# Causal attention of the last stage as one block: four heads at a time, six of the projection chunks between the units

### What is the reference?

```python
def _L1_ffn_ref(x, w_qkv, w_o, g1, b1, wg, w1, bb1, w2, bb2, g2, b2):
    qkv = x @ w_qkv                       # x is the layer-normed input
    q, k, v = jnp.split(qkv, 3, axis=-1)
    q, k, v = (to_heads(q), to_heads(k), to_heads(v))
    scores = jnp.einsum('bhqd,bhkd->bhqk', q, k) / jnp.sqrt(jnp.float32(hd))
    causal = jnp.tril(jnp.ones((s, s), bool))
    scores = jnp.where(causal, scores, jnp.finfo(scores.dtype).min)
    attn = jax.nn.softmax(scores, axis=-1)
    o = jnp.einsum('bhqk,bhkd->bhqd', attn, v)
    o = o.transpose(0, 2, 1, 3).reshape(b, s, d) @ w_o
    h = layernorm(x + o, g1, b1)
    ...
```

### What does the change do?

Both functions become one, `causal_attention`, in one block.

- The units are ordered by chunk c (four heads), then row tile m, then head g in the chunk. A group of four heads is finished before the next begins.
- The chunks are projected in the order of `CHUNKS`. The first six (q0, k0, v0, q1, k1, v1) come ahead of the units, alternating between banks 7 and 6. The other six go between the units: `PIECES_FROM` gives the step in which the first of a chunk's four matmuls is issued, the others follow one a step. These use bank 7, and a chunk's first matmul waits until the chunk before it has left the bank (`chunk_taken`). Bank 6 is now the only bank for values.
- q and k are split by chunk: ScalarE writes the high part straight from PSUM (`take`), VectorE the low part as PSUM minus high part (`split`). Both stand in the units' steps, one and two steps after the chunk's last matmul. There are two buffers for q and two for k.
- The stacks have two slots of one chunk each. 20 transfers a chunk go on SP, four (the low row of k) on GpSimd, 64 KB each. For chunks 2 and 3 they wait until the scores of the chunk that held the slot are done. TensorE waits for the stack at the first unit of a chunk (`wait_for_stack`).
- A finished chunk of heads is copied to `xnT` by ScalarE; the first one goes to `att_first` since `xnT` is still read by projections, and GpSimd copies it over later.
- SP clears old semaphores ahead of the stack transfers.

The diff, cut to its core:

```diff
+VALUE_BANK, PIECE_BANK = 6, 7
+CHUNKS = ["q0", "k0", "v0", "q1", "k1", "v1", "v2", "v3", "q2", "k2", "q3", "k3"]
+FRONT = 6
+PIECES_FROM = {"v2": 0, "v3": 5, "q2": 10, "k2": 16, "q3": 22, "k3": 28}
+def causal_attention(k, ctx, xn, loads):
...
-                for n in range(2):
-                    e.wait_ge(s_lo, n + 1)
-                    for r, lo in enumerate(((0, 1, 0), (0, 0, 1))[n]):
-                        for g in range(4):
-                            e.dma_start(stack[n][r * DH:(r + 1) * DH, g, :, :].bitcast(F32),
-                                        part[lo][g * DH:(g + 1) * DH, :, :].bitcast(F32)).then_inc(s_stack, 16)
-                    e.wait_ge(s_stack, 12 * 16 * (n + 1))
-                k.clear_old(e)
...
-                for n, dst in enumerate((qT, kT)):
-                    e.wait_ge(s_qkcp, DT * (n + 1))
-                    if n > 0:
-                        e.wait_ge(s_stack, 12 * 16)
-                    e.tensor_copy(part[0][:], dst[:]).then_inc(s_hi, 1)
-                    e.wait_ge(s_hi, n + 1)
-                    e.tensor_tensor(part[1][:], dst[:], part[0][:].bitcast(F32), ALU.subtract).then_inc(s_lo, 1)
...
+    stack = {kind: k.sbuf(ctx, f"{kind}_stack", [QROWS, 2, NG, T], F32R) for kind in "qk"}
...
-    todo = [(i, h) for i in range(TT) for h in range(H)]
+    units = [(c, m, g) for c in range(DT) for m in range(TT) for g in range(NG)]
...
+    def chunk_bank(name):
+        at = CHUNKS.index(name)
+        return (PIECE_BANK, VALUE_BANK)[at % 2] if at < FRONT else PIECE_BANK
+    def chunk_taken(name):
+        return (s_free, of_v.index(name) + 1) if name[0] == "v" else (s_clo, of_qk.index(name) + 1)
+    def bank_before(name):
+        return next((c for c in reversed(CHUNKS[:CHUNKS.index(name)]) if chunk_bank(c) == chunk_bank(name)), None)
+    def wait_for_stack(e, c):
+        e.wait_ge(s_stack[c % 2], 5 * NG * 16 * (c // 2 + 1))
+        e.wait_ge(s_klow[c % 2], NG * 16 * (c // 2 + 1))
+    def finished(n, after):
+        return [name for name, first in PIECES_FROM.items() if first + DT - 1 + after == n]
+    def stack_rows(e, kind, c, rows, done):
+        e.wait_ge(s_clo, of_qk.index(f"{kind}{c}") + 1)
+        if c >= 2:
+            e.wait_ge(s_score, NG * TT * (c - 1))
+        for r in rows:
+            lo = {"q": (0, 1, 0), "k": (0, 0, 1)}[kind][r]
+            for g in range(NG):
+                e.dma_start(stack[kind][r * DH:(r + 1) * DH, c % 2, g, :].bitcast(F32),
+                            part[kind, c % 2][lo][g * DH:(g + 1) * DH, :].bitcast(F32)).then_inc(done[c % 2], 16)
...
             k.clear_old(e)
+            for c in range(DT):
+                stack_rows(e, "q", c, (0, 1, 2), s_stack)
+                stack_rows(e, "k", c, (0, 1), s_stack)
+            for b in range(2):
+                e.wait_ge(s_stack[b], 5 * NG * 16 * 2)
...
+            for c in range(DT):
+                stack_rows(e, "k", c, (2,), s_klow)
+            e.wait_ge(s_cmm, len(CHUNKS))
+            e.wait_ge(s_att, 1)
+            e.tensor_copy(k.xnT[:, 0, :], att0[:]).then_inc(s_moved, 1)
...
+            def piece(name, d):
+                kind, m = name[0], int(name[1])
+                if d == 0 and bank_before(name) is not None:
+                    e.wait_ge(*chunk_taken(bank_before(name)))
+                rows = slice(m * P, (m + 1) * P)
+                if kind == "v":
+                    lhsT, rhs = k.xnT[:, d, rows], w[:, d, 2 * D:]
+                else:
+                    first = "qk".index(kind) * D + m * P
+                    lhsT, rhs = w[:, d, first:first + P], k.xnT[:, d, :]
+                ins = e.matmul(k.bank(chunk_bank(name)), lhsT, rhs, start=d == 0, stop=d == DT - 1)
+                if d == DT - 1:
+                    ins.then_inc(s_cmm, 1)
...
+                if m == 0 and g == 0:
+                    wait_for_stack(e, c)
...
+                e.wait_ge(s_free, m + 1)
+                if m == 0 and c == 0:
+                    e.wait_ge(*chunk_taken(CHUNKS[FRONT - 1]))
+                if m == 0 and c > 0:
+                    e.wait_ge(s_att, c)
...
+            norm.pe_turn(e, xn)
+            e.wait_ge(norm.s_xT, DT)
+            e.wait_ge(s_w, 16)
+            for name in CHUNKS[:FRONT]:
+                for d in range(DT):
+                    piece(name, d)
             for n in range(N + 5):
                 if n < N:
                     scores(n)
                 if 3 <= n <= N + 2:
                     turn(n - 3)
+                for name, first in PIECES_FROM.items():
+                    if first <= n < first + DT:
+                        piece(name, n - first)
                 if n >= 5 and (n - 5) % NG == NG - 1:
                     values(n - 5 - (NG - 1))
...
+            def take(name):
+                kind, m = name[0], int(name[1])
+                e.wait_ge(s_cmm, CHUNKS.index(name) + 1)
+                if kind == "v":
+                    e.activation(v[:, m, :], k.bank(chunk_bank(name)), ACT.Copy).then_inc(s_free, 1)
+                    return
+                if m >= 2:
+                    wait_for_stack(e, m - 2)
+                e.activation(part[kind, m % 2][0][:], k.bank(chunk_bank(name)), ACT.Copy).then_inc(s_chi, 1)
+            norm.act_root(e)
+            for name in CHUNKS[:FRONT]:
+                take(name)
+            for n in range(N + 5):
+                if n < N:
+                    c, m, g = units[n]
+                    h = NG * c + g
+                    s, t1 = s_sb[n % NS][:, 0:(m + 1) * P], top[:, m, h:h + 1]
+                    e.wait_ge(s_top, 2 * n + 2)
+                    e.activation(s, s, ACT.Exp, scale=scale, bias=t1, accum_out=den[:, m, h:h + 1]).then_inc(s_exp, 1)
+                for name in finished(n, 1):
+                    take(name)
...
+                if n >= 5 and (n - 5) % (NG * TT) == NG * TT - 1:
+                    c = (n - 5) // (NG * TT)
+                    e.wait_ge(s_val, TT * (c + 1))
+                    if c == 1:
+                        e.wait_ge(s_cmm, len(CHUNKS))
+                    e.activation(k.xnT[:, c, :] if c else att0[:], k.bank(VALUE_BANK), ACT.Copy).then_inc(s_att, 1)
...
+            def split(name):
+                kind, m = name[0], int(name[1])
+                if kind == "v":
+                    return
+                hi, lo = part[kind, m % 2]
+                e.wait_ge(s_chi, of_qk.index(name) + 1)
+                e.tensor_tensor(lo[:], k.bank(chunk_bank(name)), hi[:].bitcast(F32), ALU.subtract).then_inc(s_clo, 1)
...
+                for name in finished(n, 2):
+                    split(name)
...
```

More of the change, by code:

```diff
@@ L3044, in causal_heads @@
-def causal_heads(k, ctx, v, stack, causal):
-    nc = k.nc
+VALUE_BANK, PIECE_BANK = 6, 7
[3 more added lines that the diff above has]
+def causal_attention(k, ctx, xn, loads):
+    nc, i = k.nc, k.i
+    w = k.sbuf(ctx, "w_qkv", [P, DT, 3 * D], F32)
+    v = k.sbuf(ctx, "v", [P, TT, D], F32)
+    part = {(kind, b): [k.sbuf(ctx, f"{kind}_{n}", [P, T], F32R) for n in ("hi", "lo")] for kind in "qk" for b in range(2)}
+    stack = {kind: k.sbuf(ctx, f"{kind}_stack", [QROWS, 2, NG, T], F32R) for kind in "qk"}
+    causal = k.sbuf(ctx, "causal", [P, (TT - 1) * P + T], F32)
@@ L3047, in causal_heads @@
     s_sb = [k.sbuf(ctx, "s", [P, T], F32) for _ in range(NS)]
     pT = [k.sbuf(ctx, "probT", [P, TT, P], F32) for _ in range(NB)]
+    att0 = k.sbuf(ctx, "att_first", [P, T], F32)
     top = k.sbuf(ctx, "top", [P, TT, H], F32)
     den = k.sbuf(ctx, "den", [P, TT, H], F32)
+    norm = Norm(k, ctx)
+    s_w, s_causal = k.sem("s_ffnw"), k.sem("s_causal")
+    s_cmm, s_chi, s_clo, s_free = k.sem("s_chunk_mm"), k.sem("s_chunk_hi"), k.sem("s_chunk_lo"), k.sem("s_v_copied")
+    s_stack, s_klow = [[k.sem(f"s_{n}") for _ in range(2)] for n in ("stack", "k_stack_low")]
@@ L3069, in scores @@
             def scores(n):
-                i, h = todo[n]
-                width = (i + 1) * P
+                c, m, g = units[n]
+                width = (m + 1) * P
+                if m == 0 and g == 0:
+                    wait_for_stack(e, c)
                 if n >= 3:
                     e.wait_ge(s_top, 2 * (n - 3) + 1)
-                e.matmul(k.bank(n % 3)[:, 0:width], stack[0][:, h % 4, h // 4, i * P:(i + 1) * P],
-                         stack[1][:, h % 4, h // 4, 0:width], start=True, stop=True).then_inc(s_score, 1)
+                e.matmul(k.bank(n % 3)[:, 0:width], stack["q"][:, c % 2, g, m * P:(m + 1) * P],
+                         stack["k"][:, c % 2, g, 0:width], start=True, stop=True).then_inc(s_score, 1)
@@ L3081, in turn @@
                     e.wait_ge(*copied(n - 3))
-                for m in range(i + 1):
-                    ins = e.transpose(k.bank(3 + n % 3)[:, m * P:(m + 1) * P], s_sb[n % NS][:, m * P:(m + 1) * P],
+                for a in range(m + 1):
+                    ins = e.transpose(k.bank(3 + n % 3)[:, a * P:(a + 1) * P], s_sb[n % NS][:, a * P:(a + 1) * P],
```

(10 more changed lines are left out.)

141 lines of the change are left out of this document (44 added, 97 removed).

### What does the profiler show before the change?

One profiled execution on the slowest core, in us unless ns is written; L12 is line 12 of the kernel. 1 busy time (PEld: TensorE's weight loads), 2 busy tenths in 40 slices (PEclk: granted clock), 3 DMA queues, 4 the chain that ended last, 5 costly groups with the idle time before them and its releaser, 6 DMA issues. The chain is left out here.

```text
span 4094.7 us, 51581 instructions
## 1 busy us (share of the span) xinstructions
PE 3784.9 (92%) x17986; PEld 2227.0 (54%) x17986; DVE 2805.9 (69%) x3506; ACT 2340.8 (57%) x3656; POOL 1865.2 (46%) x1116
## 2 busy tenths in 40 slices
PE   7999999999999976789999899999999988769998
PEld 6887444444444342247888644444444435448886
DVE  4333877777777368946888777777777463568888
ACT  2223677777777734423777536666666731437775
POOL 1001587887887818920000248888888810000001
PEclk9999999999999987989999979999999999779999
DMA  9997566676666512022888867777777531318887
GB/s 314 330 340 255 136 154 156 150 158 152 154 155 155 125 60 85 0 96 94 319 318 321 288 167 174 176 172 168 173 174 176 127 88 53 62 77 318 323 320 267
DMA packets 295662, 750.50 MB, mean 183 GB/s; under 512 B 55630, under 2 KB 89167, under 8 KB 260843
## 3 DMA queue, kind: packets, MB, share of 16 engines
q1 hardware_dynamic: 246522, 570.48, 42.0%
q0 software_dynamic: 48880, 176.71, 21.6%
HBM read 475.44 MB, written 98.96 MB: 140 GB/s over the span
## 5 line engine op out<-in xcount | busy, mean ns | idle before, releaser
L993 ACT ACTIVATE prob<-psum 128x512 f32<-128x512 f32 x1628 | 917.9, 598 | 399.6 <-PE psum L869 368.2
L1185 POOL TENSOR_TENSOR den_pool<-den_pool,prob 128x1024 f32<-128x1024 f32 x405 | 1020.1, 2519 | 77.7 <-DVE den_pool L1094 31.6
L869 PE MATMUL psum<-q_stack,k_ring 98*128 98x512 f32 x2048 | 959.9, 499 | 20.5 <-ACT prob L993 16.8
L1065 DVE CUSTOM_DVE_ANT_0 psum<-psum,mask_q 128x1024 f32<-128x1024 f32 x512 | 626.9, 1234 | 227.0 <-PE psum L831 209.2
L1061 DVE TENSOR_REDUCE row_max<-psum 128x1 f32<-128x1024 f32 x512 | 609.8, 1219 | 222.1 <-PE psum L831 216.7
L869 PEld LDWEIGHTS psum<-q_stack,k_ring 98*128 98x128 f32 x2048 | 394.9, 194 | 524.8 <-ACT psum L999 199.8
L831 PE MATMUL psum<-k_ring,q_stack 96*128 96x512 f32 x2048 | 669.1, 409 | 8.9 <-DVE row_max L1061 4.7
L1945 DVE TENSOR_TENSOR weight_lo<-weight_raw,weight_hi 128x2048 fp32r<-128x2048 f32 x180 | 411.2, 2289 | 113.2 <-ACT weight_hi L1941 113.0
L880 PE MATMUL psum<-prob,x 128*32 128x512 f32 x3256 | 473.8, 607 | 3.1 <-ACT prob L993 0.8
L831 PEld LDWEIGHTS psum<-k_ring,q_stack 96*128 96x128 f32 x2048 | 389.5, 194 | 94.6 <-issue 17.7
L2120 POOL DMA_DIRECT2D y_slots<-xnT x28 | 15.3, 547 | 861.9 <-ACT xnT L2224 861.9
(11 more groups left out here) (465 smaller groups left out, 6588.3 us busy)
## 6 DMA issues: line engine op xcount, KB each, us to landing
den_dma<-prob POOLq DMA_DIRECT2D x211, 512.0 KB, 5.1
k_ring<-k_hi SPq DMA_DIRECT2D x1024, 64.0 KB, 2.3
weight_raw<-in_L_ffn_Wu SPq DMA_DIRECT2D x60, 1024.0 KB, 7.2
weight_raw<-in_L_ffn_Wd SPq DMA_DIRECT2D x60, 1024.0 KB, 5.3
weight_raw<-in_L_ffn_w SPq DMA_DIRECT2D x60, 1024.0 KB, 6.3
den_dma<-xnT POOLq DMA_DIRECT2D x72, 512.0 KB, 5.0
k_ring<-k_lo SPq DMA_DIRECT2D x512, 64.0 KB, 2.7
w_o<-in_L_ffn_w SPq DMA_DIRECT2D x30, 1024.0 KB, 6.9
```

The costliest lines, as they stand in the source:

```text
L869: e.matmul(out, k_ring[:, n % kring, kt * P:(kt + 1) * P], q_stack[h % n_q][:], start=not masked, stop=True, skip_group_check=masked and b ...
L993: e.activation(prob[b // 2 % n_p][:, b % 2, :], bank_of("block", b), ACT.Exp, scale=scale).then_inc(s_exp, 1)
L1065: e.tensor_tensor_reduce(out=max_banks(q), in0=max_banks(q), in1=masks[0][:, i, 2 * c2 * KC:2 * (c2 + 1) * KC], scale=1.0, scalar=-3.0e38, ...
L1185: e.tensor_tensor(den[:], den[:], tile, ALU.add).then_inc(s_dpool, 1)
```

### How fast was the old version?

| | us |
|---|---|
| runs of the kernel (3): median, lowest, highest | 4099.58, 4095.28, 4101.65 |
| the profiled execution | 4096.43 |
| its span | 4094.7 |
| attention of the last stage, from the first load (3451.0) to the last copy to `xnT` (3603.3) | 152 |

### What was expected?

Bounds taken: TensorE in projections, transfers in the hole, VectorE in units. Terms -38.4 + 0.5 + 5.0 + 2.4 + 2.8 + 0.5 sum to -27.2 us, giving 4069.2 to 4072.4; 4071 was taken, range 4061 to 4084.

### Did it help?

Run time went down by 0.64%.

The changed kernel takes 4072.8 us (median of four runs, 4068.43 to 4074.38) beside 4097.43 for the kernel before (4093.21 to 4101.65) on the same chip. The ratio is 0.9936 with a 95% interval of 0.9924 to 0.9947: faster by 0.64%, 24.6 us. The forecast was 4071 with a range of 4061 to 4084.

The account below looks back on a forecast made before the run.

Parts of the forecast that it names:

- TensorE's excess: Six chunks between units: groups where TensorE takes longer than VectorE cost 5.0 us; bounds 0 (TensorE runs ahead) and 8.
- hand-overs: Late chunks waiting for bank 7: v3 and q2 cost one VectorE step each, 2.4 us; k2, q3, k3 nothing; bounds 0 and 6.
- Units after six chunks: Start of the units: first score moves from 3522.50 to about 3484.1, gaining 38.4 us.
- First stack: Transfers filling the first stack before the first score: 0.5 us late; bounds nothing and 6.7 us.
- busy throughout: Sign in the first 32 units: about 49 us instead of 38, with TensorE always busy at clock 1.00.
- Splits: VectorE: four splits of 0.69 us now lie between the units, costing 2.8 us, at least 0 where TensorE is longer.
- Table: ScalarE at the start: exponential table load (1.28 us) now behind the sixth chunk's take; 0.5 us taken.
- Order of the units: Heads first, rows second: same widths, same sum, stack slots refilled in time; cost 0, at most 2.6 us.
- the rival: Clock falls in units 32 to 63, which have no pieces: +4.1 us, about 4075 us; chance 0.15.
- The slower rival: First 32 steps all at 1.2 GHz: 44.7 us in place of 5.0, total 4115 us; chance 0.03.
- the pieces fit in for nothing: Late chunks between units cost no excess and no hand-over: -7.4 us, so 4063 us; chance 0.08.
- a late stack: First stack late by up to 6.7 us and clock falling in the pause: 6 to 12 us, 4077 to 4083; chance 0.12.

Follow-up runs that it names:

- chunks spread: Changed kernel with late chunks starting at steps 0, 6, 12, 19, 26, 33: 4068.3 us; with half the late products also left out, attention 119.51 us.
- takes early: Changed kernel with ScalarE's takes and VectorE's splits of late chunks each one step earlier, pieces unmoved: 4064.37 us, 0.992 of the kernel before.
- table early: Changed kernel with a one-column exponential behind ScalarE's square roots, so its table loads before the first chunk: attention 125.90 us.
- no piece: Changed kernel with all twelve chunks projected ahead of the units: 4084.03 us, 0.9968 of the kernel before.
- splits done twice: Changed kernel with each late split of q2, k2, q3, k3 done an extra time into a spare tile: attention 131.73 us.
- takes, spread and table together: Changed kernel with chunks spread, exponential table loaded early, takes and splits one step early: 4062.63 us, 0.9917 of the kernel before.

### Why was the prediction right, and where its steps were not?

The time is 1.8 us from the forecast, in its range and on its side. In the traces the gain was 25.1 for the 27.2 of the sum. The path was right: the first score, the order of work and what lies on VectorE. That the sum held so well is partly luck, since two of its terms were off in opposite directions: TensorE's excess was some 3.8 too high, the hand-overs some 4.0 too low, with a fall of the clock of 1.58 behind one of them that had no term.

**Units after six chunks: -38.4.** Measured -38.9. Right, with the reason given: the stretch had been bound by the transfers behind the last projection, and the first score now follows the projections.

**First stack: +0.5.** Measured 0. The transfers took 0.62 us each on SP, near the 0.59 assumed.

**TensorE's excess: +5.0.** Mis-sized: with the chunks spread half of the products are worth 1.5 us, and with the takes early what is left for all of them in units 0 to 31 after the other terms is about 1.2 (below). The two come from different kernels and do not add up; by both, 1 to 3 us is an estimate for all six chunks. The cleanest single figure is that of units 0 to 3, where no hand-over and no split stands: 3.90 with the table early, against 3.37 with no piece, so 0.53 where the forecast had 1.6. That TensorE runs ahead of VectorE and evens the groups out, as the lower bound of 0 allowed, would explain the rest, but no run was made to show it.

**Hand-overs of bank 7: +2.4.** This is the step that failed. It priced two of five and set k2, q3 and k3 at 0, since there "TensorE is idle then anyway". They waited 1.34 (k2), 1.43 (q3) and 1.24 (k3). The step counted from when the product is done; the hand-over is set by where take and split stand in their queues, behind a step's exponential and division. TensorE's idle time is then not free, since the next score stands behind the waiting product. Moving takes and splits alone by one step took 7.9 us out of units 0 to 31, 1.58 of it the fall of the clock and so some 6.35 the hand-overs, just above the 6 of the upper bound. TensorE was therefore not busy throughout, as the forecast expected (42.06 of 50.00 us); with the takes early it nearly is (the second figure is TensorE's busy time):

```profile
3482.00:3524.00 42.00, 40.65 (x266) 23.73 (x268) 37.00 (x168) 31.27 (x92) 2.41 (x5) 1.00 0.31 73
```

**Splits: +2.8.** Three of them stand in the first 32 units, 2.07; the fourth lengthens units 32 to 35 to 4.15 for 3.55 without. About right; doubled, each also lengthened a hand-over.

**Table: +0.5.** Measured 0.54.

So 11.75 us in units 0 to 31 are: hand-overs 6.35, clock 1.58, splits 2.07, table 0.54, and 1.2 for TensorE's products as the remainder, not measured by itself. The forecast's terms for the same units were 2.4, 0, 2.07, 0.5 and 5.0, in all 10.0.

**Order of the units: 0.** Slightly off: with nothing between them, units 16 to 31 take 19.57 us for 19.12 in the old order, and units 32 to 47 the same; 0.45 a chunk, which for the last two chunks and together with the fourth split (0.6) is the 1.5 that units 32 to 63 grew by. The trace shows no wait of TensorE for a stack at units 16, 32 or 48.

**The rivals.** The clock did fall in units 32 to 63, as the rival said, but it did not cost 4.1 us. Units 40 to 43 ran at a mean clock of 0.55 in their usual time of 5.15 us:

```profile
3546.90:3552.10 5.20, 4.44 (x30) 2.94 (x30) 4.92 (x23) 3.64 (x11) 0.00 (x0) 0.55 0.34 77
```

TensorE has the time to spare at that width. Where the fall meets units 36 to 39 or 52 to 55, which carry the values of the widest tile, it costs some 1.0 us, as with takes one step early (5.82 us at 0.73, of 4.7):

```profile
3528.80:3534.60 5.80, 4.78 (x51) 3.53 (x52) 4.01 (x22) 3.67 (x14) 0.41 (x1) 0.73 0.46 112
```

On the rule of the Trainium skill named in the prediction ("TensorE: Matmul & The Clock Gate", Part 4): the clock is low in some stretches without pieces and 1.00 in others with as many turns (width 384 in the kernel before, in the last row), so no run here shows that turns are the reason. The slower rival (half clock through the first 32 steps) did not come: the mean there is 0.97. That the pieces fit in for nothing did not come either, nor did a late stack.

### What carries over to other kernels?

Where chunks of one engine's work share a buffer with copies on other engines, price the hand-over by the place of the copy in its queue, not by the copy's duration: every instruction ahead of it that waits for the loop's slowest engine closes a circle, and each circle costs about a step. Put the copy directly behind the last product, or leave an empty step or two before the next chunk; one of the two was enough here: with the takes early alone units 0 to 31 take 42.20, which less the 0.54 of the table is 41.66, and with takes, spread and table together 41.67. And idle time of an engine is only free if nothing that others wait for is queued behind what it waits for.

### What was not expected of the hardware?

The granted clock fell from 1.00 to 0.50 behind waits of TensorE as short as 1.24 us (units 28 to 31 of the changed kernel) and 1.93 us (splits done twice), in the midst of work; other waits of 1.3 to 1.5 us left it alone in the same trace, and one of 1.83 us with the splits done twice. A fall cost nothing in units 40 to 43, which had TensorE's time to spare, some 1.0 us where the values of the widest tile stand, and 1.58 us in a group with pieces. A transfer of 64 KB into a stack cost GpSimd about 0.5 us to issue (four in 1.97 us) and SP 0.62, while VectorE worked, and twelve a chunk on GpSimd held nothing up. What decides when the clock falls was not settled.
